# Shared expert of the last four token tiles as four blocks behind the routed blocks

## The diff under test

The shared expert keeps its chunks for the first 12 tiles (`EARLY_T`). Of the last 512 tokens only the first projection of chunk 0, which has the router's logits, stays where it was. The rest becomes four late blocks, 79 to 82, of 128 rows: their rows are stored to DRAM ahead and loaded as blocks are; the shared weights are a 17th expert, loaded and split again; the activation is SiLU of the first projection, then the product. Their result is added from PSUM to the tile. Statistics and norms of the other 12 tiles move between the late blocks. In each gather round the last four tiles come first. Block 1's load waits for what block 2's waited for; the loads of blocks 8 to 11 are issued together at step 6.

```diff
-    SHU = SHC * NBLK
+    NBS = NBLK - 1
+    SHD = SHC * NBS
+    EARLY_T = NBS * (SEQ // NBB) // P
+    LATE = TILES - EARLY_T
...
+    NBT = MAXB + LATE
...
-        UNITS = [(nb, 0) for nb in range(NBLK)] + [(nb, c) for nb in range(NBLK) for c in range(1, SHC)]
+        UNITS = [(nb, 0) for nb in range(NBLK)] + [(nb, c) for nb in range(NBS) for c in range(1, SHC)]
...
-        E0_AT = {2: [0], 3: [1], 4: [2], 5: [3], 6: [4], 7: [5], 8: [6, 7], 9: [8], 10: [9, 10]}
+        E0_AT = {2: [0], 3: [1, 2], 4: [3, 4], 5: [5, 6], 6: [7, 8], 7: [9, 10]}
...
-            for e in range(1, NE):
+            for e in range(1, NE + 1):
...
-                for t in range(TILES):
+                for t in list(range(EARLY_T, TILES)) + list(range(EARLY_T)):
...
+            for j in range(LATE):
+                act.dma_start(x1_dram[j * P:(j + 1) * P, :], acc[:, EARLY_T + j, :]).then_inc(x1_st, 16)
...
-                if b == 1:
-                    act.wait_ge(sc_st[1], 16 * TILES + 16)
-                elif b == 2:
+                elif b == 1:
 
                     for k, needed in enumerate(landed):
                         act.wait_ge(sc_st[k + 1], needed)
...
                 elif b == EARLY:
-                    for k in range(2, TOPK):
+                    for k in range(1, TOPK):
                         act.wait_ge(sc_st[k], 16 * TILES + 16)
...
-                nc.scalar.activation(z[b % 2][:, 0:HID], bank(5 * (b % 2))[:, 0:HID], ACT.Copy).then_inc(z_cp, 1)
+                nc.scalar.activation(z[b % 2][:, 0:HID], bank(5 * (b % 2))[:, 0:HID], ACT.Copy if b < MAXB else ACT.Silu).then_inc(z_cp, 1)
...
-            shared_hi(8)
-            shared_hi(9)
+            shared_silu(8)
+            shared_hi(7)
             load_block(0)
...
-            shared_silu(10)
-            shared_hi(10)
-            shared_store(2)
+            shared_store(1)
             load_block(1)
-            shared_silu(11)
-            shared_hi(11)
+            shared_silu(9)
+            shared_hi(8)
             block_x_hi(0)
...
                 elif b == 1:
                     for n in range(3, 7):
                         load_block(n)
-                elif b < MAXB - 5:
+                elif b == 2:
+                    load_block(7)
+                elif b == 6:
+                    for n in range(EARLY, 12):
+                        load_block(n)
+                elif 6 < b < NBT - 5:
                     load_block(b + 5)
...
+                if b == MAXB + 1:
+                    out_root(0)
+                elif b == MAXB + 2:
+                    out_norms(0, range(5, 8))
+                elif b == MAXB + 3:
+                    out_root(1)
...
+            def late_add(j):
+
+                b, t = MAXB + j, EARLY_T + j
+                dve.wait_ge(blk_done, b + 2)
+                dve.wait_ge(g_ld[t], added(t))
+                nc.vector.tensor_tensor(acc[:, t, :], bank(4 + 3 * (b % 2)), acc[:, t, :], ALU.add).then_inc(late_ok, 1)
...
+                if b == MAXB:
+                    out_stats(0, 4)
+                elif b == MAXB + 1:
+                    out_stats(4, 8)
+                    out_variance(0)
+                elif b == MAXB + 2:
+                    out_factors(0)
+                    out_stats(8, 12)
+                elif b == MAXB + 3:
+                    out_stats(12, 14)
+                    out_variance(1)
...
-            pe.wait_ge(h3_ok, 1)
-            third(3, ranks_at(1))
             pe.wait_ge(fw_lo, 8)
-            pe.wait_ge(h1_cp, 5)
-            hidden(5)
+            pe.wait_ge(h1_cp, 3)
+            hidden(5, ranks_at(1))
...
             down(6)
             down(7)
-            hidden(10)
-            down(8)
-            hidden(11)
-            down(9)
-            down(10)
...
             block_x(0)
-            down(11)
+            down(SHD - 1)
             before = None
-            for b in range(MAXB + 1):
+            for b in range(NBT + 1):
```

More of the change, by code:

```diff
@@ L58, in post_ln_attention_moe_kernel @@
     INIT_COPIES = -(-MAXB * P // INIT_ROWS)
+    NBT = MAXB + LATE
+    assert HSH == HID
     EARLY = 8
@@ L75, in post_ln_attention_moe_kernel @@
     ys_dram = nc.dram_tensor("expert_rows_dram", (MAXB * P, D), f32, kind="Internal").ap()
+    x1_dram = nc.dram_tensor("late_tokens_dram", (LATE * P, D), f32, kind="Internal").ap()
     sh_dram = nc.dram_tensor("shared_rows_dram", (TILES * P, D), f32, kind="Internal").ap()
@@ L149, in post_ln_attention_moe_kernel @@
         SW2[SHC - 1] = view(35840, 2, D)
-        HB = [view(at, 2, BLK) for at in (34816, 24576)]
+        HB = [view(at, 2, BLK) for at in (24576, 34816)]
         W1_AT, W3_AT, W2_AT = 0, 2 * KD * HID, 4 * KD * HID
@@ L189, in post_ln_attention_moe_kernel @@
         z = [small[:, s, 0:HPAD] for s in range(2)]
-        STAGED = [0, 4, 5, 0, 1, 4, 5, 0, 0, 1, 2, 4, 0, 1, 2, 3]
+        STAGED = [3, 4, 5, 0, 1, 4, 5, 3, 0, 1, 2, 3]
         def staged(t):
@@ L259, in post_ln_attention_moe_kernel @@
         rt_step, iota_ok, m_ok, rk_mm, rk_rd = (sem(n) for n in ("rt_step", "iota_ok", "m_ok", "rk_mm", "rk_rd"))
-        pos_ok, tab_ok, zpad_ok = sem("pos_ok"), sem("tab_ok"), sem("zpad_ok")
-        xs_init, ys_init = sem("xs_init"), sem("ys_init")
+        pos_ok, tab_ok = sem("pos_ok"), sem("tab_ok")
+        rows_init, x1_st, late_ok = sem("rows_init"), sem("x1_st"), sem("late_ok")
         sc_st = [sem(f"sc_st{k}") for k in range(TOPK)]
@@ L360, in shared_rows, with added @@
             return (PAD, 0) if c == 0 else (0, c * P - PAD)
-        UNITS = [(nb, 0) for nb in range(NBLK)] + [(nb, c) for nb in range(NBLK) for c in range(1, SHC)]
+        UNITS = [(nb, 0) for nb in range(NBLK)] + [(nb, c) for nb in range(NBS) for c in range(1, SHC)]
         assert SHC == 3
-        UNIT_BANKS = [(0, 2), (1, 4), (3, 5), (6, 2), (0, 1)] + [((3, 0), (1, 2))[u % 2 == 0] for u in range(5, SHU)]
-        H_ORDER = [0, 1, 2, 4, 3] + list(range(5, SHU))
+        UNIT_BANKS = [(0, 2), (1, 4), (3, 5), (6, 2), (0, 1)] + [((3, 0), (1, 2))[u % 2 == 0] for u in range(5, len(UNITS))]
+        H_ORDER = [u for u in range(len(UNITS)) if u != NBS]
+        assert len(H_ORDER) == SHD
+        def added(t):
+            return 16 * (TOPK + (t < EARLY_T))
         def down_unit(d):
             return UNITS.index(divmod(d, SHC))
-        E0_AT = {2: [0], 3: [1], 4: [2], 5: [3], 6: [4], 7: [5], 8: [6, 7], 9: [8], 10: [9, 10]}
-        NORM_GROUPS = [(0, 6), (6, 11), (11, 16)]
-        BY_POOL = [3, 4, 5, 9, 10, 13, 15]
+        E0_AT = {2: [0], 3: [1, 2], 4: [3, 4], 5: [5, 6], 6: [7, 8], 7: [9, 10]}
+        NORM_GROUPS = [(0, 8), (8, 14), (14, 15), (15, 16)]
+        BY_POOL = [0, 1, 2, 3, 4, 8, 9, 10]
         block = ctx.enter_context(nc.Block())
@@ L443, in _ @@
                 sp.dma_start(raw[r:P, 2, :], w2_shared[h:h + P - r, :]).then_inc(wraw_ld[2], 16)
-            for e in range(NE):
+            for e in range(NE + 1):
                 for i in range(PIECES):
@@ L450, in _ @@
                         kind, k = divmod(i, KD)
-                        rows = (w1_routed, w3_routed)[kind][e, k * P:(k + 1) * P, :]
+                        src = (w1_routed, w3_routed)[kind][e] if e < NE else (w1_shared, w3_shared)[kind]
+                        rows = src[k * P:(k + 1) * P, :]
                         sp.dma_start(raw[:, n % 3, 0:HID], rows).then_inc(wraw_ld[n % 3], 16)
@@ L455, in _ @@
                         m = LAST_ROWS if k == HC - 1 else P
-                        sp.dma_start(raw[0:m, n % 3, :], w2_routed[e, k * P:k * P + m, :]).then_inc(wraw_ld[n % 3], 16)
-            for t in (0, 1, 3, 2, 4, 5, 6, 7, 9, 8, 10, 11, 12, 13, 14, 15):
+                        src = w2_routed[e] if e < NE else w2_shared
+                        sp.dma_start(raw[0:m, n % 3, :], src[k * P:k * P + m, :]).then_inc(wraw_ld[n % 3], 16)
+            for t in (0, 5, 1, 6, 2, 7, 3, 4, 8, 11, 9, 12, 10, 13, 14, 15):
                 before = sum(p < t for p in BY_POOL)
@@ L553, in _ @@
                 pool.wait_ge(sc_st[k], 16)
-            pool.wait_ge(xs_init, 16 * INIT_COPIES)
+            pool.wait_ge(rows_init, 16 * (INIT_COPIES + TOPK + 1))
             pool.wait_ge(x1_ok, TB + TB // 2)
@@ L564, in _ @@
             pool.wait_ge(tab_ok, 1)
-            for e in range(1, NE):
+            for e in range(1, NE + 1):
                 if e == 1:
-                    pool.wait_ge(h_mm, SHU)
+                    pool.wait_ge(h_mm, SHD)
                     pool.wait_ge(fw_lo, SHP + PIECES)
                 elif e < NWS:
-                    pool.wait_ge(o_mm, SHU)
+                    pool.wait_ge(o_mm, SHD)
                 else:
@@ L580, in _ @@
                         pool.wait_ge(sc_st[k], 16 * TILES + 16)
-                    for t in range(TILES):
+                    for t in range(EARLY_T):
                         nc.gpsimd.dma_start(acc[:, t, :], sh_dram[t * P:(t + 1) * P, :], accum_op=ALU.add).then_inc(g_ld[t], 16)
@@ L591, in _ @@
```

(149 more changed lines are left out.)

## The computation

```python
scores = jax.nn.sigmoid(logits) + gate_b
weights, indices = jax.lax.top_k(scores, TOP_K)          # TOP_K = 4
weights = weights / weights.sum(-1, keepdims=True)
shared_out = jax.nn.silu(x @ w1_shared) * (x @ w3_shared) @ w2_shared
...
h3 = jax.nn.silu(h1 * h2)                                # routed experts
experts_out = jnp.einsum('btec,ecd->bted', h3, w2_routed)
routed_out = jnp.einsum('bted,bte->btd', experts_out, router_probs)
return shared_out + routed_out
...
x = _layernorm(x + _L0_ffn_ref(x, ...), axis=-1)
```

## Where the time went without the edit

| | |
|---|---|
| median of 3 runs | 1087.09 us (1086.53 to 1087.29) |
| profiled execution | 1087.01 us |
| its span | 1085.1 us |
| TensorE busy | 1062.1 us, 98% of the span |
| GpSimd busy | 582.4 us, 54% |
| VectorE, ScalarE busy | 452.1 us, 42%; 377.4 us, 35% |
| chain that ended last | TensorE 97%, VectorE 2% |

### Profiler output for the unedited kernel

One profiled execution on the slowest core, in us unless ns is written; L12 is line 12 of the kernel. 1 busy time (PEld: TensorE's weight loads), 2 busy tenths in 40 slices (PEclk: granted clock), 3 DMA queues, 4 the chain that ended last, 5 costly groups with the idle time before them and its releaser, 6 DMA issues.

```text
span 1085.1 us, 17583 instructions
## 1 busy us (share of the span) xinstructions
PE 1062.1 (98%) x5719; PEld 931.3 (86%) x5719; DVE 452.1 (42%) x980; ACT 377.4 (35%) x704; POOL 582.4 (54%) x578
## 2 busy tenths in 40 slices
PE   9999999999999999999999999999999999999993
PEld 7888888888888888788899999999999999999992
DVE  5355443336653345883433333333333332322225
ACT  4234322215333223422233333333333333333334
POOL 4120410013003005467789996999387984888773
PEclk9999999999999999999999999999999999999996
DMA  6210345640007797148886679556455663699987
GB/s 215 87 31 1 100 162 194 221 167 21 1 1 245 245 336 243 33 174 304 295 277 177 184 187 252 178 176 179 127 165 166 179 180 119 169 216 222 218 158 232
DMA packets 90722, 185.42 MB, mean 171 GB/s; under 512 B 12560, under 2 KB 40976, under 8 KB 89488
## 3 DMA queue, kind: packets, MB, share of 16 engines
q10 hardware_dynamic: 26944, 88.22, 23.9%
q1 hardware_dynamic: 46928, 58.06, 18.4%
q0 software_dynamic: 16768, 38.02, 15.6%
HBM read 136.03 MB, written 89.98 MB: 208 GB/s over the span
## 4 chain that ended last, share of the span: by engine, by line
PE 97%; DVE 2%; DMA 0%; ACT 0%; issue 0%; ACTq 0%
PE ps L1344 86%; PE ps L1695 3%; PE ps L1710 2%; PE ps L1350 1%; PE ps L1520 1%; PE ps L1486 1%; DVE bst L1317 1%; DMA acc<-_attn_hidden_states_dram 0%; DVE acc L1002 0%; PE ps L1397 0%; DVE R L954 0%; PE ps L1454 0%; PE ps L1390 0%; DVE rstd L986 0%; DVE rstd L993 0%
## 5 line engine op out<-in xcount | busy, mean ns | idle before, releaser
L1344 PE MATMUL ps<-R 128*128 (+2 forms) x4683 | 1000.5, 368 | 2.2 <-DVE R L954 2.0
L1344 PEld LDWEIGHTS ps<-R 128*128 128x128 f32 (+1 forms) x4683 | 814.4, 188 | 117.1 <-issue 7.0
L954 DVE TENSOR_TENSOR R<-ps,R 128x512 fp32r<-128x512 f32 (+1 forms) x282 | 181.8, 651 | 416.4 <-ACT R L878 252.5
L517 POOL TENSOR_TENSOR R<-raw,R 128x352 fp32r<-128x352 f32 (+2 forms) x165 | 171.3, 1038 | 13.0
L515 POOL TENSOR_TENSOR R<-raw,ones 128x352 fp32r<-128x352 f32 (+2 forms) x165 | 145.2, 880 | 53.0 <-PE ps L1344 36.8
L478 POOL TENSOR_TENSOR R<-raw,ones 128x512 fp32r<-128x512 f32 x27 | 31.1, 1152 | 264.4 <-PE ps L1344 216.3
L596 POOL DMA_INDIRECT acc<-expert_rows_dram,pos x64 | 99.5, 1555 | 19.9 <-issue 18.3
L611 ACT ACTIVATE R<-ps 128x512 fp32r<-128x512 f32 x124 | 70.2, 596 | 92.4 <-PE ps L1520 46.3
L859 ACT ACTIVATE R<-ps 128x512 fp32r<-128x512 f32 x79 | 47.3, 598 | 144.1 <-PE ps L1695 144.1
L888 ACT ACTIVATE scratch<-ps,small 128x512 f32<-128x512 f32 x79 | 54.4, 688 | 100.9 <-PE ps L1344 77.7
L562 POOL DMA_INDIRECT sorted_tokens_dram<-acc,pos x64 | 65.0, 1015 | 41.1 <-DVE pos L1209 22.2
(11 more groups left out here) (150 smaller groups left out, 516.4 us busy)
## 6 DMA issues: line engine op xcount, KB each, us to landing
raw<-in_L_ffn_w_routed_dram SPq DMA_DIRECT2D x128, 176.0 KB, 2.6
R<-sorted_tokens_dram ACTq DMA_DIRECT2D x79, 260.0 KB, 3.3
sorted_tokens_dram<-_attn_hidden_states_dram ACTq DMA_DIRECT2D x5, 4095.0 KB, 14.8
expert_rows_dram<-scratch ACTq DMA_DIRECT2D x79, 256.0 KB, 3.9
raw<-in_L_ffn_w_routed_dram SPq DMA_DIRECT2D x32, 256.0 KB, 3.0
acc<-_attn_hidden_states_dram SPq DMA_DIRECT2D x23, 256.0 KB, 4.5
raw<-in_L_attn_c_attn_w_dram SPq DMA_DIRECT2D x17, 256.0 KB, 5.6
acc<-shared_rows_dram POOLq DMA_DIRECT2D x16, 256.0 KB, 14.7
```

The costliest lines, as they stand in the source:

```text
L517: nc.gpsimd.tensor_tensor(lo, src, hi.bitcast(f32), ALU.subtract).then_inc(fw_lo, 1)
L954: nc.vector.tensor_tensor(dst, src, hi.bitcast(f32), ALU.subtract).then_inc(done, 1)
L1344: ins = nc.tensor.matmul(dst, lhs(a), rhs(b_), start=first and i == 0, stop=last and i == 2)
```

## On the chip

Change in run time: -0.54%.

The changed kernel takes 1080.48 us (median of five runs, 1079.71 to 1082.67) against 1087.08 us before (1086.28 to 1087.29): a ratio of 0.9946, 95% interval 0.9932 to 0.9961. It is faster by 6.6 us, where 1096 us was forecast.

A forecast was written before the change was run, and what follows sets the result against it. TensorE's stream sets the end, its move forward limited by GpSimd's split of expert 1. 1085.1 + 26.9 - 9.2 - 8.7 gives a span of 1094.1 us, with 1.9 us beyond the span 1096 us; range 1082 to 1103.

The forecast's parts named there:

- four late blocks: Appended to the end of TensorE's stream: four blocks at 6.72 us each add 26.9 us.
- the tail: From the last matmul's end to the span's end: 18.2 us shrinks to an estimated 9 us, a term of -9.2 us.
- the number of blocks of expert 0: Start of the routed blocks: at least five from the trace, six taken, letting TensorE's stream move forward by 8.7 us.
- a shorter expert behind it: Routed blocks after expert 0: short experts there would limit the stream's move forward in the same way; no size given.
- The mechanism: GpSimd gets no faster; expert 1's eighth piece, split at 567.3 us, limits when its first block's third projection can start.
- eight blocks or more: Expert 0 fills that many, its followers are long too, the stream moves the whole 21.9 us: 1083 us; no separate chance.
- the second round of scatters: ScalarE's queue: ScalarE waits for these, over at about 513 us, ahead of shared-expert work; no cost given.
- Removing 96 matmuls: Ahead of the blocks in TensorE's stream: 96 matmuls of 512 columns taken out, 21.9 us less.

## Looking back

### Why the prediction was wrong

The main cause of the outcome is the tail. The four late blocks let the statistics and norms of the other twelve tiles run beside matmuls, and 6.25 us follow the last matmul instead of 18.25: 12.0 us gained, against 7.6 us by which the stream of matmuls ends later. With the norms put back behind the late blocks, all else as changed, 18.3 us followed and the kernel took 1093.19 us, slower than the 1087.32 us before. That the stream ends only 7.6 us later rests on its start: the blocks begin 22.3 us earlier and nothing stops them. With GpSimd held up for another 20 us ahead of its split of expert 1, by 16 scatters whose result nothing reads, the kernel took 1099.29 us.

The step that failed is the number of blocks of expert 0, and with it the size of one term. The prediction saw that GpSimd, bound by its 64 scatters, has the weights of expert 1 ready hardly earlier than before, so that the stream can move forward only as far as expert 0's blocks reach. It found from the trace that these are at least five, and then took six, which allowed the stream to move by 8.7 us. No row carried the six. Expert 0 fills eight blocks, numbered 0 to 7. In the changed kernel the third projections (with w3) of eight blocks began before the eighth piece of expert 1 was split, the last at 561.87 us against 564.0; and with GpSimd held up for the 20 us, TensorE waited 13.6 us at the first projection (with w1) of block 8 and for no weights of expert 1 before it. With eight blocks the stream moved the whole 22.3 us, and the third projection of block 8 came 4.6 us after its weights (568.57 against 564.0 us), its down projection 3.3 us (577.63 against 574.4). Nor did a shorter expert behind it hold the stream, as the prediction feared: TensorE did not wait once from 521.67 to 1061.99 us. The mechanism was right, the size of this term was off by 13.6 us (22.3 against 8.7), where the forecast span of 1094.1 us and the measured one of 1080.7 lie 13.4 us apart.

The trace of the kernel before held an upper limit as well, which was not read. Expert 4 takes the weight slot of expert 0, and GpSimd may begin its split only when the last block of expert 0 is through. It began without a wait at 616.86 us, when the down projections of eleven blocks were done (TensorE had begun the third projection of block 12 at 616.18 us):

```profile
616.86 0.77 POOL L515 TENSOR_TENSOR R<-raw,ones 128x352 fp32r<-128x352 f32 x1
```

So the trace left five to eleven blocks open, and six lay near the low end. The prediction named the outcome "eight blocks or more", at 1083 us, as the strongest way to the other side, but the lower end of its range, 1082 us, was too high.

The prediction also had ScalarE wait for the second round of scatters ahead of shared-expert work. That wait did not come either, for the same reason. The timeline of ScalarE's queue after shows the load of block 1:

```profile
504.47 1.16 ACTq L866 DMA_DIRECT2D R<-sorted_tokens_dram  x1
```

It went out at 504.47 us, before the last scatter of the second round began at 508.39. The kernel waits for a round here only if an expert that the round can reach lies in the first eight blocks. A token's four experts are sent in rising order of their numbers, so the second round cannot reach expert 0, and all eight blocks are expert 0's.

The tail was estimated at 9 us after the last matmul, which no row carried, and took 6.25, which is 2.8 us in favour. The four late blocks were put at 26.9 us; the stretch that holds them grew by 29.9, of which 1.6 us are half clock at block 1 (granted clock 0.53), 0.8 a slightly slower pace of the routed blocks, and 0.7 us the wait behind ScalarE's table load. These two errors nearly cancel, by luck. Removing 96 matmuls was put at 21.9 us and gave 22.3.

The load order, which the prediction did not price, holds the gain up: with the loads of blocks 8 to 11 three blocks earlier ScalarE stood 15.3 us behind a scatter, and the kernel took 1095.55 us.

### What to carry to other kernels

When work moves to the end of a stream, price what it hides there as well as what it costs: here the stream ended 7.6 us later, and that paid because the norms of twelve tiles went under the four blocks. When a bound depends on data (how many blocks an expert has), look in the trace for its limit on both sides, count it from the inputs where that can be done, and let the forecast cover all that is left open; don't settle on one value that no row carries. And in a queue in program order a load that waits for a far event belongs behind all that is due sooner: three steps later brought no wait here and spared 15 us.

### What the runs showed of the hardware

A pause of TensorE can cost more than its length. With GpSimd's split 20 us later TensorE waited 13.6 us, and twelve matmuls behind the wait took 3.88 us instead of 2.16; with the loads of blocks 8 to 11 three blocks earlier it waited 12.4 us, and the next 21 matmuls took 6.03 us instead of 4.26. The granted clock shows why: it was 0.68 over 555.5 to 561.6 us in the second, and this is the stretch in the first. A row is the stretch and its length, busy time and number of instructions of TensorE, its weight loads, VectorE, ScalarE and GpSimd, then the granted clock (1.00 is full), the DMA share and GB/s.

```profile
577.00:582.00 5.00, 4.21 (x15) 3.91 (x15) 0.00 (x0) 0.36 (x1) 4.76 (x7) 0.55 0.37 103
```

The same happened, but not each time, after a pause of only 1.8 us. Ahead of the first projection of block 1 the kernel before and the changed kernel both pause that long; the stretch behind it in the kernel before:

```profile
540.00:542.40 2.40, 2.28 (x16) 2.27 (x16) 0.00 (x0) 0.06 (x1) 1.79 (x3) 1.00 0.97 348
```

and in the changed kernel:

```profile
518.00:521.50 3.50, 3.50 (x14) 3.43 (x15) 0.00 (x0) 0.00 (x0) 2.59 (x4) 0.53 1.00 392
```

Twelve matmuls took 2.18 us in the first and 3.62 us in the second. Of three other variants of the changed kernel, all with a pause of 1.79 us at this place, two ran the twelve in 2.17 and 2.19 us and one in 3.19. The Trainium skill, page "TensorE: Matmul & The Clock Gate", "Part 1: The HAM clock gate", tells of two levels of TensorE's clock, 1.2 and 2.4 GHz. The trace agrees: 0.53 of full is about the lower level, and 1.00 is the upper. The granted clock goes with the spread of the runs: the changed kernel's five took 1082.50 and 1082.67 us at a mean granted clock of 0.997, and 1080.48, 1079.71 and 1079.72 us at 0.999. What makes the same pause drop the clock in one execution and not in another was not tried and stays open.
